# Attention's first slot reordered with the token sort at its head, moments taken ahead of additions in the last phase, and the first logits transposed inside the next product

**Profiler page.** One profiled execution on the slowest core, in us unless ns is written; L12 is line 12 of the kernel. 1 busy time (PEld: TensorE's weight loads), 2 busy tenths in 40 slices (PEclk: granted clock), 3 DMA queues, 4 the chain that ended last, 5 costly groups with the idle time before them and its releaser, 6 DMA issues.

```text
span 1225.6 us, 20389 instructions
## 1 busy us (share of the span) xinstructions
PE 1168.6 (95%) x6468; PEld 931.7 (76%) x6468; DVE 688.1 (56%) x1501; ACT 455.7 (37%) x706; POOL 267.5 (22%) x390
## 2 busy tenths in 40 slices
PE   6899999999999789999999999999999999899996
PEld 5665666676675568887788888899999998778885
DVE  5676556666656647765467534434334433666744
ACT  3255334434436223322333324344434433333332
POOL 3122404414415401222002530000000001443302
PEclk8989999999999989999999999999999999999999
DMA  8357774423533332333134683344444522655530
GB/s 247 85 164 213 228 233 117 125 69 88 137 86 112 98 119 96 112 121 121 52 103 134 228 267 105 117 148 162 137 150 149 168 84 86 198 182 169 173 121 35
DMA packets 128207, 169.76 MB, mean 139 GB/s; under 512 B 17504, under 2 KB 70752, under 8 KB 128096
## 3 DMA queue, kind: packets, MB, share of 16 engines
q1 hardware_dynamic: 110704, 129.30, 34.6%
q0 software_dynamic: 9776, 32.51, 7.5%
q10 hardware_dynamic: 7616, 6.57, 2.3%
HBM read 95.98 MB, written 47.19 MB: 117 GB/s over the span
## 4 chain that ended last, share of the span: by engine, by line
PE 46%; DVE 4%; POOL 2%; issue 1%; ACT 1%; ACTq 0%
PE bank L861 19%; PE bank L924 16%; PE bank L1570 3%; PE bank L1571 3%; PE bank L1572 3%; POOL routed_rows_io L1471 2%; PE bank L1600 1%; PE bank L1623 1%; DVE shared_held L1930 1%; DVE routed_h_f L1941 1%; ACT routed_h_hi L1709 0%; DVE routed_h_lo L1946 0%; DVE shared_held L1935 0%; DVE acc L2007 0%; POOL routed_rstd L1460 0%
## 5 line engine op out<-in xcount | busy, mean ns | idle before, releaser
L924 PE MATMUL bank<-store,shared_held 128*128 128x512 f32 (+1 forms) x840 | 187.4, 379 | 3.8 <-DVE shared_held L1930 3.2
L924 PEld LDWEIGHTS bank<-store,shared_held 128*128 128x128 f32 x840 | 150.8, 188 | 36.9 <-DVE shared_held L1930 7.3
L488 PE MATMUL psT<-store 128*128 128x512 f32 x576 | 155.3, 404 | 5.1 <-DVE store L712 3.1
L668 ACT ACTIVATE acc<-psE 128x512 f32<-128x512 f32 x160 | 93.0, 599 | 130.3 <-PE psE L578 90.9
L796 DVE CUSTOM_DVE_ANT_0 psS<-psS,attn_mask 128x512 f32<-128x512 f32 (+3 forms) x256 | 119.8, 514 | 30.7 <-PE psS L557 30.5
L488 PEld LDWEIGHTS psT<-store 128*128 128x128 f32 x576 | 104.5, 192 | 24.2 <-issue 3.7
L1471 POOL DMA_INDIRECT routed_rows_io<-sorted_y,routed_pos x32 | 37.0, 1155 | 375.7 <-DMA sorted_y<-routed_rows_io 313.2
L861 PE MATMUL bank<-shared_held,routed_h_hi 128*128 x624 | 116.4, 328 | 0.3 <-DVE routed_h_lo L1971 0.3
L430 POOL TENSOR_SCALAR_AFFINE_SELECT acc<-acc 128x256 f32<-128x256 f32 (+1 forms) x160 | 56.9, 362 | 226.7 <-ACT acc L668 226.5
L861 PEld LDWEIGHTS bank<-shared_held,routed_h_hi 128*128 128x128 f32 x624 | 100.8, 188 | 0.9 <-issue 0.7
L861 PE MATMUL bank<-store 128*128 x351 | 91.1, 403 | 0.0
(11 more groups left out here) (292 smaller groups left out, 2011.7 us busy)
## 6 DMA issues: line engine op xcount, KB each, us to landing
sorted_x<-attn_zero SPq DMA_DIRECT2D x19, 768.0 KB, 6.4
shared_raw<-in_L_ffn_Sg_dram SPq DMA_DIRECT2D x44, 256.0 KB
shared_raw<-in_L_ffn_Su_dram SPq DMA_DIRECT2D x44, 256.0 KB
shared_raw<-in_L_ffn_Sd_dram SPq DMA_DIRECT2D x44, 256.0 KB
routed_rows_io<-sorted_x SPq DMA_DIRECT2D x39, 256.0 KB, 2.8
sorted_y<-routed_rows_io SPq DMA_DIRECT2D x39, 256.0 KB, 2.1
attn_qS<-attn_ch_hi SPq DMA_DIRECT2D x128, 64.0 KB
routed_gu_raw<-in_L_ffn_Wg_dram SPq DMA_DIRECT2D x8, 704.0 KB
```

What stands on the lines that cost most here:

```text
L488: last = pe.matmul(out, lhs[a](k), rhs[c](k), start=(s[-1] == 0 and k == 0), stop=(s[-1] == 2 and k == KC - 1))
L668: act.activation(p_f[:, u, :], psE[:, n % 2, :], ACT.Exp, scale=SCALE).then_inc(exp_done, 1)
L924: last = pe.matmul(out, w[:, slot, at + k * P:at + (k + 1) * P], x_part(k), start=(g == 0 and k == 0), stop=(g == 2 and k == KC - 1))
```

**Old kernel.**

| | before |
|---|---|
| median time | 1229.55 us |
| profiled execution, its own time | 1227.31 us |
| its span | 1225.6 us |
| mean granted TensorE clock | 0.986 |
| TensorE matmul busy | 1168.6 us (95%) |
| TensorE weight load busy | 931.7 us (76%) |
| VectorE busy | 688.1 us (56%) |
| ScalarE busy | 455.7 us (37%) |
| GpSimd busy | 267.5 us (22%) |
| HBM read and written | 117 GB/s over the span |

**Computes.**

```python
# attention, 16 heads of 32
att = softmax(where(causal, q @ k.T / sqrt(hs), -inf));  x = layernorm(x + (att @ v) @ w_proj + b_proj)
# expert chosen by token id, 4 experts, all three weights are ctx_2048[e]
expert = minimum(itok // 6250, 3)             # ids are clipped to 0..24999 first
x = layernorm(x + (silu(x @ Wg[e].T) * (x @ Wu[e].T)) @ Wd[e].T)
# router: softmax over 8 experts, top 2; shared expert of width 1408 behind a sigmoid gate
moe = sum_k weight_k * (silu(x @ Wg[e_k]) * (x @ Wu[e_k])) @ Wd[e_k]
shared = sigmoid(x @ Wsg) * ((silu(x @ Sg) * (x @ Su)) @ Sd)
x = layernorm(x + moe + shared)
```

**Patch.** In the list of attention's slot 0, the rest of the token sort (RT2 1 and 2) and the transposed maxima (M) come right behind the first part of Q(2), and the first two P2 units are put among the last parts of K(2). In the last phase the moments of a tile are taken ahead of one of the additions of the same chunk, and the tile is normalised behind the additions. The transposes of the first logits move into the next product of the shared expert, behind its first four matmuls.

```diff
@@ attention_steps
+        if s == 0:
+            steps += head[:1] + [("RT2", 1), ("M", 0), ("RT2", 2)] + head[1:5] + [p2[0], p1[0], head[5], p2[1], p1[1]]
+            head, p1, p2 = [], p1[2:], p2[2:]
         for n, one in enumerate(head):
             ...
             steps += [one] + left[n:n + 1] + (p1[n - 3:n - 2] if n >= 3 else [])
             if n == 4:
                 steps += [("M", s)]
-        if not head:
+        if s > NG - 3:
             steps += p1[:2] + [("M", s)]
             p1 = p1[2:]
-        else:
+        elif s:
             p1 = p1[3:]
         ...
-            if m in (6, 9) and s == 0:
-                one += [("RT2", 1 + m // 9)]
@@ routed_phase, GpSimd
-                for t in ADD_AT.get(n, []):
+                adds = ADD_AT.get(n, [])
+                ahead = 0 if n > PART + 2 else 1
+                for t in adds[:ahead]:
+                    gather(t + 2)
+                if n in FINAL_AT:
+                    power(FINAL_AT[n], FINAL_AT[n])
+                for t in adds[ahead:]:
                     if t + 2 < NT:
                         gather(t + 2)
-                if n in FINAL_AT:
-                    power(FINAL_AT[n], FINAL_AT[n])
-                    if FINAL_AT[n]:
-                        store_out(FINAL_AT[n] - 1)
+                if FINAL_AT.get(n):
+                    store_out(FINAL_AT[n] - 1)
@@ routed_phase, TensorE
-            logits_turn(0)
-            shared_up(1, lambda g: turn(2 * QT + g) if g < QT else None)
+
+            def turns_within(g):
+                if g == 0:
+                    logits_turn(0)
+                if g < QT:
+                    turn(2 * QT + g)
+
+            shared_up(1, turns_within)
@@ routed_phase, VectorE
-                for t in ADD_AT.get(n, []):
+                adds = ADD_AT.get(n, [])
+                ahead = 0 if n > PART + 2 else 1
+                for t in adds[:ahead]:
                     routed_add(t)
                 if n in FINAL_AT:
                     ...
                     moments(t)
-                    normalise(t)
+                for t in adds[ahead:]:
+                    routed_add(t)
+                if n in FINAL_AT:
+                    normalise(FINAL_AT[n])
```

**After the run.** New time over old: 0.9962, so close to no change.

The changed kernel took 1223.29 us, the median of five runs (1221.59 to 1226.48), against 1229.55 us before (1228.96 to 1230.07, five runs). The ratio is 0.9962, with a 95% interval of 0.9948 to 0.9975: 4.7 us less, between 3.1 and 6.4. The medians alone lie 6.3 us apart.

The account below looks back on a forecast made before the run. The prediction took TensorE to bound the kernel, with only its idle time in three places to win: 1229.55 - 2.4 (last phase) - 1.3 (logits) + 0.8 (first slot) = 1226.65 us, predicted as 1226.6, range 1224.3 to 1229.3 us.

Parts of the forecast that it names:

- The last phase: Chunk adding two tiles: VectorE's 2.96 us root wait and TensorE's 2.85 us idle shrink; 2.4 us off.
- the other chunks stay bound by TensorE: Last phase: only the chunk that adds two tiles gains, 2.4 us; nothing is counted for the other chunks.
- the forecast's opening: Whole kernel: TensorE bounds it, so only TensorE's own idle time in the three places can be won.
- the moments ahead of the second addition: Chunk adding two tiles: lets GpSimd take the root behind the first two gathers; normalising starts near 1057.8 instead of 1060.14.
- The logits: Before the first logits' transposes: four matmuls fill most of TensorE's 1.46 us idle time; 1.3 us off.
- The first slot: Attention's first slot: K(2) waits for Q(2)'s bank, TensorE idles about 4.1 us, group 2 stacks later; 0.8 us added.
- The other 0.4 us: First slot: TensorE arriving late itself adds 0.4 us, beside 0.4 us for the later stacking of group 2.
- The way to the other side: First slot: longer idle brings longer half clock and late later stacks, costing 4.5 us and ending at 1230.3 us.

**Why the prediction missed the size of the gain.**

The forecast was 1226.6 us with a range of 1224.3 to 1229.3. The direction was right. The median of 1223.29 us lies below the range, while the ratio of 0.9962, taken from 1229.55 us, gives 1224.9 us, just inside it; the forecast gain of 2.9 us compares with 4.7 us by that ratio. The main cause of the measured gain is in the last phase: GpSimd computes each tile's reciprocal root ahead of the gathers instead of behind them. With that one change of GpSimd's order the kernel took 1223.02 us against 1227.61, a ratio of 0.9965, and the last phase was 4.6 us shorter in the trace, against 4.5 us with the whole change.

**The last phase, forecast at -2.4 us, measured at -4.5 us. This is the step that failed.** The forecast counted one chunk, the one that adds two tiles, where TensorE idles 2.85 us in the profile. That was right in size: with the edit in that chunk alone its period fell from 11.33 to 9.12 us. It went on to say that "the other chunks stay bound by TensorE", and they weren't. The next seven took 8.36 to 8.59 us, where later ones take 8.19. In each of the first six, VectorE waited 1.7 us for the root, which stood behind two gathers of 1.4 and 0.95 us in GpSimd's queue, and so the weight split reached TensorE up to 0.4 us later each time than TensorE alone would have needed it. One of these chunks in the kernel before, where the input of the root is there at 1075.58 us and a gather queued ahead of it runs first:

```profile
1075.43 0.15 DVE L2015 TENSOR_SCALAR routed_veps<-routed_mv 128x1 f32<-128x1 f32 x1
...
1075.71 0.95 POOL L1471 DMA_INDIRECT routed_rows_io<-sorted_y,routed_pos  x1 [0.30 <-issue]
...
1076.68 0.58 POOL L1460 TENSOR_TENSOR routed_rstd<-routed_veps,powm 128x1 f32<-128x1 f32 x1
...
1077.29 0.61 DVE L2019 TENSOR_SCALAR acc<-acc,routed_mv,routed_rstd 128x512 f32<-128x512 f32 x1 [1.71 <-POOL routed_rstd L1460]
```

The Trainium skill says on its page "PSUM — Partial Sum Buffer", under "Engine vs sequencer instructions", that GpSimd's queue is strictly first in, first out; the trace agrees, since the root started at 1076.68 us, 1.1 us behind its input.

Between the product behind the chunk of two and the first half-width product the time fell from 133.46 to 131.14 us, 2.3 us that were not in the sum. With the edit in the chunk of two alone it stayed at 133.51 us.

That this stage went at the pace of VectorE and GpSimd shows in one more profile. With the logits' transposes alone moved, the last phase is that of the kernel before, but TensorE's granted clock stood at 0.50 from 1062 to 1064 us, its level of 1.2 GHz, and the product behind the chunk of two took 7.11 us:

```profile
1061.52 7.11 PE L924 MATMUL bank<-store,shared_held 128*128 128x512 f32 x24 [2.85 <-DVE shared_held L1936]
1071.21 5.60 PE L924 MATMUL bank<-store,shared_held 128*128 128x512 f32 x24
1079.40 5.60 PE L924 MATMUL bank<-store,shared_held 128*128 128x512 f32 x24
```

That chunk took 9.69 us. VectorE began its splits every 8.57 to 8.63 us all the same; TensorE took the next two chunks at 8.19 us and one at 8.29, caught up, and then fell back to 8.58. The stretch as a whole took 133.51 us, no longer than with the clock at full. So at this place TensorE had time to spare, and the forecast's opening, that only TensorE's own idle time in the three places can be won, was wrong too.

Three places of the profile before showed it. The period of the product's starts was one (8.58 us, against 8.19 further on). The waits were another: TensorE's weight loads waited 6.3 us in seven times for the split between 1062 and 1120 us, of which the 3.3 us of the first chunk leave 3.0 us for six more. The third was the page's chain that ended last, which ran through GpSimd's gathers for 2% of the span. Before:

```profile
PE bank L861 19%; PE bank L924 16%; PE bank L1570 3%; PE bank L1571 3%; PE bank L1572 3%; POOL routed_rows_io L1471 2%; PE bank L1600 1%; PE bank L1623 1%; DVE shared_held L1930 1%; DVE routed_h_f L1941 1%; ACT routed_h_hi L1709 0%; DVE routed_h_lo L1946 0%; DVE shared_held L1935 0%; DVE acc L2007 0%; POOL routed_rstd L1460 0%
```

and after, where the gathers (L1472) are at 0% and the chain's share on TensorE's product is 18% instead of 16%:

```profile
PE bank L862 19%; PE bank L925 18%; PE bank L1575 3%; PE bank L1576 3%; PE bank L1577 3%; PE bank L1605 1%; PE bank L1628 1%; PE bank L1536 0%; POOL routed_rows_io L1472 0%; DVE shared_held L1941 0%; PE bank L1544 0%; PE bank L1518 0%; DMA shared_raw<-in_L_ffn_Sd_dram 0%; POOL out_dram L1480 0%; DVE routed_h_f L1952 0%
```

The forecast named the moments ahead of the second addition as what lets the root start. That is not needed: with VectorE's order as before and GpSimd's alone changed, the chunk of two took 9.06 us. VectorE's order alone was not run.

**The logits, forecast at -1.3 us, measured at -0.95 us.** The mechanism, four matmuls that run while TensorE would wait for the copied logits, was right, and its size was not: they fill 0.9 us of the 1.46 us and 0.55 us is left. From the first transposes of the last phase to the first full up product the time fell from about 28.53 us, in the five other profiles with the old order, to 27.57 and 27.60. The pair of profiles alone shows 2.5 us, since TensorE's clock fell in the one before, which cost it 1.6 us.

**The first slot, forecast at +0.8 us, is within what the times can't resolve.** With the maxima's transposes (M) between them, K(2) took the bank that Q(2) held, and ScalarE wrote the maxima before it copied Q(2). This came as forecast: TensorE's wait at K(2) was 4.9 us (forecast about 4.1), and Q(2) is copied 0.46 us later behind the last V tile (forecast 0.4). The first P1 unit of group 2 came 0.2 to 0.6 us later with the slot's change alone, and 0.7 to 1.2 us later with the whole change, than in the kernels with the old order; why the two differ is not shown. The other 0.4 us, TensorE arriving late itself, was wrong: it was early and waited 2.01 us for the stacked keys. With this part alone the kernel took 0.9996 times the time before, 0.9985 to 1.0007, so from 1.8 us less to 0.9 us more.

In the trace the parts add up to -4.5, -0.95 and about +0.7 us (the mean of the two slot intervals with the new order, 25.69 us, less the mean of the five with the old, 25.03), which is -4.8, beside the -4.7 us of the ratio. The medians' -6.3 us holds more than the change explains; single runs vary by several us, and between the profiles the start of the last V tile (44.1 to 48.3 us), the stretch from attention's second slot to the last phase (493.9 to 497.4 us) and TensorE's clock vary by that much without any edit.

The way to the other side, a slot that costs 4.5 us by half clock and late stacks, did not come. In the profile after, the clock did fall at the long idle stretch, but for a shorter time than before. Busy times and granted clock, before:

```profile
54.00:58.00 4.00, 2.11 (x10) 1.19 (x7) 2.01 (x6) 3.04 (x3) 0.29 (x1) 1.00 0.36 85
...
60.00:72.00 12.00, 10.66 (x41) 8.64 (x41) 9.71 (x53) 4.96 (x9) 2.74 (x8) 0.72 0.37 86
```

After:

```profile
54.00:58.00 4.00, 3.57 (x9) 2.88 (x10) 0.37 (x1) 0.00 (x0) 0.00 (x0) 0.60 0.28 66
...
60.00:72.00 12.00, 9.03 (x44) 6.54 (x42) 10.37 (x47) 4.77 (x9) 2.91 (x8) 1.00 0.41 94
```

Worked out from such windows between 44 and 80 us, the time at half clock was 3.4 us in both profiles with the slot's new order, and 6.7 to 10.3 us in the five with the old one. Whether this is the slot's doing stays open: with a similar order, M behind the first part of K(2), it was about 17 us, with the clock at 0.57 from 50 to 60 us and 0.65 from 60 to 72.

**What to carry to other kernels.**

Measure the period of a repeated stage by its starts and compare it with the shortest one in the same trace; a stage that is late by 0.4 us each time has no large wait to find on TensorE, and here seven such chunks (2.3 us) were worth as much as the one wait of 2.85 us (2.2 us won). When a small result is needed by another engine, look at what stands ahead of it in its own engine's queue: moving one 0.56 us operation ahead of two gathers of 0.95 to 1.4 us each gave the main gain. To credit parts of a change below half a per cent, compare intervals between events in several profiles, since a single pair held 1.6 us of clock that was not the change's.

**What the runs showed of the hardware.**

The root takes longer beside an addition. On GpSimd it took 0.55 to 0.58 us in the kernel before, in the middle 0.57 us. With the whole change ten of its 16 took 0.99 to 1.02 us, all of them started while VectorE added; the other six took 0.55 to 0.58 us. With GpSimd's order alone changed, so that VectorE only waits, it was 0.56 us again. The timeline of the changed kernel shows the two side by side:

```profile
1070.38 1.61 DVE L2018 SCALAR_TENSOR_TENSOR acc<-routed_rows_io,routed_coef,acc 128x512 f32<-128x512 f32 x2
...
1070.55 1.01 POOL L1461 TENSOR_TENSOR routed_rstd<-routed_veps,powm 128x1 f32<-128x1 f32 x1 [2.20 <-DVE routed_veps L2026]
```

The Trainium skill, on its page "SBUF — State Buffer" under "SBUF: two separate sides", says that VectorE, in an operation with two SBUF inputs, and a GpSimd operation that reads SBUF take a shared pair of ports one at a time, for a whole instruction, whichever starts first. The traces agree. In the kernels with the whole change and with the last phase's change alone, 19 roots started some 0.17 us into an addition, and each ended 0.42 to 0.43 us after the end of that addition. One root, with the last phase's change alone, started 0.20 us ahead of the addition and took 0.56 us, as if alone:

```profile
1081.11 0.56 POOL L1460 TENSOR_TENSOR routed_rstd<-routed_veps,powm 128x1 f32<-128x1 f32 x1 [3.00 <-DVE routed_veps L2020]
1081.31 1.61 DVE L2012 SCALAR_TENSOR_TENSOR acc<-routed_rows_io,routed_coef,acc 128x512 f32<-128x512 f32 x2 [0.29 <-issue]
```

No run was made to test this, so the ports as the cause are not shown by an experiment. The longer root cost nothing: VectorE was busy with the additions, and its normalising followed at once, at 1071.90 us in the first rows.

TensorE's granted clock varied between runs of the same code. From the first logits on it fell to half in one profile of the six with the old order there (0.86 over 12 us, against 1.00; 0.50, its level of 1.2 GHz, from 573 to 576 us), although TensorE had idled 1.46 to 1.48 us just before in all six. The stretch was 1.6 us longer in that profile (30.09 against 28.51 to 28.55 us). In the last phase, with the logits' change alone, at least 2 us at 0.50 made one product 1.4 us longer (7.11 against 5.74 us) and cost nothing over the whole stretch, since TensorE waited for VectorE there.
